# Second layer's projections: layer norm of batch 0 in the expert stage, q and k rows strided over 96 partitions, fills and the second load moved

**Profile.** One profiled execution on the slowest core, in us unless ns is written; L12 is line 12 of the kernel. 1 busy time (PEld: TensorE's weight loads), 2 busy tenths in 40 slices (PEclk: granted clock), 3 DMA queues, 4 the chain that ended last, 5 costly groups with the idle time before them and its releaser, 6 DMA issues. The chain is left out here.

```text
span 1458.6 us, 18522 instructions
## 1 busy us (share of the span) xinstructions
PE 1275.3 (87%) x6040; PEld 884.8 (61%) x6040; DVE 819.5 (56%) x1759; ACT 583.3 (40%) x1092; POOL 477.0 (33%) x337
## 2 busy tenths in 40 slices
PE   4999769999999999999995728999998668989897
PEld 4866658888888788888874602323332246868565
DVE  4455654444444344444447258777776466878545
ACT  1322333333333333333333512766677343434342
POOL 2200335556556455655642410111111022222100
PEclk8999669999999999999996855999999888999779
DMA  4010124343342434334310780444441201110001
GB/s 142 1 44 1 56 69 127 102 123 102 108 118 76 127 101 120 107 105 121 101 40 1 161 149 1 59 60 60 67 54 29 82 0 45 44 44 12 0 0 58
DMA packets 49438, 102.68 MB, mean 70 GB/s; under 512 B 8789, under 2 KB 21845, under 8 KB 49373
## 3 DMA queue, kind: packets, MB, share of 16 engines
q1 hardware_dynamic: 49372, 101.87, 29.1%
HBM read 88.52 MB, written 8.93 MB: 67 GB/s over the span
## 5 line engine op out<-in xcount | busy, mean ns | idle before, releaser
L907 DVE TENSOR_TENSOR d_prod<-d_silu,ps 128x512 f32<-128x512 f32 x132 | 90.8, 688 | 252.8 <-ACT d_silu L862 249.9
L1364 DVE CUSTOM_DVE_ANT_0 parts<-ps,causal 128x128 f32<-128x128 f32 (+7 forms) x256 | 183.2, 755 | 45.3 <-PE ps L1270 43.4
L951 POOL TENSOR_TENSOR d_inter<-d_prod,d_wbc 128x512 f32<-128x512 f32 x132 | 198.2, 1516 | 20.7 <-DVE d_prod L907 13.3
L941 POOL TENSOR_TENSOR d_w_lo<-raw,d_w_hi 128x768 fp32r<-128x768 f32 x66 | 122.0, 1850 | 231.0 <-ACT d_w_hi L838 230.9
L899 DVE TENSOR_TENSOR d_i_lo<-d_inter,d_i_hi 128x512 fp32r<-128x512 f32 x132 | 156.1, 1182 | 65.7 <-ACT d_i_hi L844 65.7
L772 PE MATMUL ps<-h_hi,d_w_hi 128*128 128x512 f32 x528 | 166.7, 396 | 5.5 <-POOL d_w_lo L941 4.7
L772 PE MATMUL ps<-h_lo,d_w_hi 128*128 128x512 f32 x528 | 166.1, 395 | 0.0
L772 PE MATMUL ps<-h_hi,d_w_lo 128*128 128x512 f32 x528 | 166.0, 395 | 0.0
L1344 ACT ACTIVATE xn<-ps 128x512 f32<-128x512 f32 (+3 forms) x256 | 114.1, 509 | 94.2 <-PE ps L1287 91.4
L1270 PE MATMUL ps<-qk 96*128 96x512 bf16 (+3 forms) x288 | 88.7, 378 | 53.3 <-PEq L1039 26.9
L838 ACT CAST d_w_hi<-raw 128x768 fp32r<-128x768 f32 x66 | 54.9, 833 | 198.6 <-PE ps L785 196.8
(11 more groups left out here) (260 smaller groups left out, 2200.2 us busy)
## 6 DMA issues: line engine op xcount, KB each, us to landing
d_wbc<-router_weights_t SPq DMA_DIRECT2D x132, 256.0 KB, 3.8
raw<-in_moe SPq DMA_DIRECT2D x66, 384.0 KB, 4.1
qk<-qk_parts SPq DMA_DIRECT2D x72, 128.0 KB, 7.5
qk_parts<-parts SPq DMA_DIRECT2D x16, 384.0 KB, 3.4
raw<-in_mlp SPq DMA_DIRECT2D x16, 384.0 KB, 3.1
h_t<-qk_parts SPq DMA_DIRECT2D x24, 128.0 KB, 6.7
x_tok<-in_x SPq DMA_DIRECT2D x4, 512.0 KB, 8.2
h_hi<-raw SPq DMA_DIRECT2D x32, 64.0 KB, 8.8
```

The costliest lines, as they stand in the source:

```text
L907: nc.vector.tensor_tensor(prod[:, s % 3, :], sg[:, s % 3, :], ps[:, 2 * (s % 2) + 1, :], ALU.mult).then_inc(s_t, 1)
L941: nc.gpsimd.tensor_tensor(w_lo[:, slot, :], raw[:, slot, :], w_hi[:, slot, :].bitcast(F32), ALU.subtract).then_inc(s_wlo, 1)
L951: nc.gpsimd.tensor_tensor(inter[:, s % 3, :], prod[:, s % 3, :], wbc[:, s // 2, (s % 2) * GW:(s % 2 + 1) * GW], ALU.mult).then_inc(s_int, 1)
L1364: nc.vector.tensor_tensor_reduce(masked[:, at % 3, 0:k], ps[:, bank:bank + 2, :].rearrange("p a n -> p (a n)")[:, 0:k], causal[:, SEQ - k: ...
```

**Starting point.**

| | before |
|---|---|
| time, median of 3 runs | 1463.74 us (1461.89 to 1465.89) |
| the profiled execution | 1460.38 us, span 1458.6 us |
| TensorE busy | 1275.3 us (87%) |
| VectorE busy | 819.5 us (56%) |
| ScalarE busy | 583.3 us (40%) |
| GpSimd busy | 477.0 us (33%) |
| qk <- qk_parts, 72 transfers | 128 KB each, 7.5 us from issue to landing |
| h_t <- qk_parts, 24 transfers | 128 KB each, 6.7 us |
| qk_parts <- parts, 16 transfers | 384 KB each, 3.4 us |

**Task.**

```python
x = x + gb * _L0_ffn_ref(h, ...)          # 64 experts, top 8, and a shared one
...                                        # modulation columns of layer 1
h = _layernorm(x, axis=-1) * (1 + ca) + sa
# _L1_attn_ref: 16 heads of 16
q = (x @ W_query).reshape(b, n, NUM_HEADS, HEAD_DIM).transpose(0, 2, 1, 3)
k = (x @ W_key).reshape(b, n, NUM_HEADS, HEAD_DIM).transpose(0, 2, 1, 3)
v = (x @ W_value).reshape(b, n, NUM_HEADS, HEAD_DIM).transpose(0, 2, 1, 3)
scores = jnp.einsum('bhqd,bhkd->bhqk', q, k)
scores = jnp.where(causal, -jnp.inf, scores)
attn = jax.nn.softmax(scores / jnp.sqrt(jnp.float32(HEAD_DIM)), axis=-1)
ctx = jnp.einsum('bhqk,bhkd->bhqd', attn, v)
x = x + ga * (ctx.transpose(0, 2, 1, 3).reshape(b, n, D_OUT) @ W_out + b_out)
```

**Patch.** Layer norm of groups 0 and 1 is done in units 60 to 65 of batch 1 of the expert stage: statistics at 60 and 61, powers at 61 and 62, rows at 63 and 64. The projections' block normalises groups 2 and 3 at its start. A head dimension's row of part i goes to partition r + i + 6d, where it went to 16(r + i) + d. Load 1 moves into the next block, ahead of load 2. The ones of slots 0 and 1 are written in two halves behind the differences of groups 0 and 1; those of slot 2 by GpSimd; the causal mask in the projections' block.

```diff
--- before.py
+++ after.py
@@ -132,7 +132,8 @@
             for t in range(4 * g, 4 * g + 4):
                 last = nc.vector.tensor_scalar(xn[:, t, :], x_tok[:, t, :], mv[:, t, 0:1], rstd[:, t:t + 1],
                                                ALU.subtract, ALU.mult)
-            last.then_inc(ready, 1)
+            if ready is not None:
+                last.then_inc(ready, 1)
 
         def ln_transposes(g, bank):
 
@@ -172,6 +173,17 @@
                 tick.inc(ins)
                 engine.wait_ge(tick.sem, tick.n)
             return link
+
+        def chain_maker(name):
+
+            tick = Tick(sem(name))
+
+            def on(engine):
+                def link(ins):
+                    tick.inc(ins)
+                    engine.wait_ge(tick.sem, tick.n)
+                return link
+            return on
 
         def mod_columns(layer, wmod, out, chunks):
 
@@ -678,7 +690,7 @@
                         back(g)
 
 
-        def ffn(tag, layer, pairs, w_ap, weighted, raw_in, side=None):
+        def ffn(tag, layer, pairs, w_ap, weighted, raw_in, side=None, ahead=None):
 
 
 
@@ -930,6 +942,10 @@
                                 step(b, u, u % 6)
                                 if side:
                                     side[1](dve, b * units + u)
+                                if ahead and b:
+                                    if u == units - 6:
+                                        dve.wait_ge(s_add, TB)
+                                    ahead[0](dve, u - (units - 6))
                             inter_lo(b, units - 1, (units - 1) % 6)
                         add_back(BATCH - 1)
 
@@ -972,8 +988,25 @@
                                                   it * 32 + 32 * (b * n_slot[(s // 2) % 3] + s // 6 + 1))
                             for u in range(HEAD + 6 * loops, units):
                                 straight(b, u)
-
-        ffn("d", 0, PAIRS0, a["moe"], True, raw_in_moe)
+                                if ahead and b:
+                                    ahead[1](pool, u - (units - 6))
+
+        e_ln = chain_maker("e_ahead")
+
+        def next_ln_dve(dve, n):
+
+            link = e_ln(dve)
+            if n < GB:
+                ln_stats(n, link)
+            elif 3 <= n < 3 + GB:
+                ln_rows(dve, n - 3, None, 2)
+
+        def next_ln_pool(pool, n):
+
+            if 1 <= n < 1 + GB:
+                ln_pool(pool, 2, (n - 1,))
+
+        ffn("d", 0, PAIRS0, a["moe"], True, raw_in_moe, None, (next_ln_dve, next_ln_pool))
 
         recycle(kept)
 
@@ -1012,6 +1045,7 @@
             mrow = sb(vst, "mrow", [3 * HQ * TB, P], BF16)
             parts = sb(vst, "parts", [P, 4, 3, GW], BF16)
             part1, part2, part3 = [parts[:, :, n, :] for n in range(3)]
+            causal = sb(vst, "causal", [P, SEQ])
             qk_in = [sem(f"f_qk{i}") for i in range(3)]
             s_sts = [sem(f"e_st{i}") for i in range(4)]
 
@@ -1021,7 +1055,7 @@
                 rows = qk_dram.rearrange("w n (u d) t -> w n d u t", d=HD)
                 for r, n in ((0, 3), (3, 2), (5, 1)):
                     for i in range(n):
-                        at = slice((r + i) * HD, (r + i + 1) * HD)
+                        at = slice(r + i, KR, 6)
                         sp.dma_start(qs[slot][at, :, :],
                                      rows[0, i, :, v * HQ:(v + 1) * HQ, :]).then_inc(qk_in[slot], 16)
                         sp.dma_start(ks[slot][at, :, :],
@@ -1046,8 +1080,6 @@
                                 for i in range(4):
                                     sp.wait_ge(s_sts[i], 16 * 2)
                                 load_qk(sp, 0)
-                            if j == 10:
-                                load_qk(sp, 1)
                             sp.wait_ge(s_p3, j + 1)
                             sp.dma_start(qk_dram[w, :, b * D + m * P:b * D + (m + 1) * P, col:col + GW]
                                          .rearrange("n p c -> p n c"), parts[:, j % 4]).then_inc(s_sts[j % 4], 16)
@@ -1082,30 +1114,29 @@
                     @block.vector
                     def _(dve):
                         link = chain("e_dve", dve)
-                        ln_stats(0, link)
-                        ln_stats(1, link)
-                        ln_rows(dve, 0, s_ln, 2)
-                        ln_rows(dve, 1, s_ln, 2)
+                        for g in range(GB, NG):
+                            ln_stats(g, link)
+                        for g in range(GB, NG):
+                            ln_rows(dve, g, s_ln, 2)
                         nc.vector.memset(vs[:, :, :, HD:], 1.0)
-                        nc.vector.memset(qk[KR:KM, 1, :, :], 1.0)
                         for g in range(NG):
-                            if g + 2 < NG:
-                                ln_stats(g + 2, link)
-                                ln_rows(dve, g + 2, s_ln, 2)
                             for j in range(4 * g, 4 * g + 4):
                                 dve.wait_ge(s_p1, j + 1)
                                 if j >= 4:
                                     dve.wait_ge(s_p3, j - 3)
                                 nc.vector.tensor_tensor(rest[:, j % 4, :], ps[:, 2 + j % 4, :], part1[:, j % 4, :],
                                                         ALU.subtract).then_inc(s_rest, 1)
+                            if g < GB:
+                                nc.vector.memset(qk[KR:KM, 1, g * HQ:(g + 1) * HQ, :], 1.0)
+                            if g == GB:
+                                nc.vector.memset(causal[:, 0:SEQ - P], 0.0)
+                                nc.vector.tensor_copy(causal[:, SEQ - P:SEQ], mask_s)
 
                     @block.gpsimd
                     def _(pool):
-                        ln_pool(pool, 2, range(2))
+                        ln_pool(pool, 2, range(GB, NG))
                         low_h(pool, 0, s_h).then_inc(s_hlo, 1)
                         for g in range(NG):
-                            if g + 2 < NG:
-                                ln_pool(pool, 2, (g + 2,))
                             if g + 1 < NG:
                                 low_h(pool, g + 1, s_h).then_inc(s_hlo, 1)
                             for j in range(4 * g, 4 * g + 4):
@@ -1115,7 +1146,6 @@
 
                     @block.tensor
                     def _(pe):
-                        pe.wait_ge(s_ln, 1)
                         ln_transposes(0, 0).then_inc(s_lnt, 1)
                         for g in range(NG):
                             pe.wait_ge(s_h, g + 1)
@@ -1130,7 +1160,8 @@
                                                              h_hi[:, k, g * GW:(g + 1) * GW],
                                                              start=n == 0 and k == 0, stop=False)
                             if g + 1 < NG:
-                                pe.wait_ge(s_ln, g + 2)
+                                if g + 1 >= GB:
+                                    pe.wait_ge(s_ln, g + 2 - GB)
                                 ln_transposes(g + 1, 0).then_inc(s_lnt, 1)
                             pe.wait_ge(s_hlo, g + 1)
                             for w in range(2):
@@ -1188,7 +1219,6 @@
 
                 hmax = sb(st, "hmax", [P, 2, HQ * TB])
                 hrest = sb(st, "hrest", [P, HQ * TB])
-                causal = sb(st, "causal", [P, SEQ])
                 masked = parts[:, :, :, :].rearrange("p a n c -> p (a n c)").bitcast(F32).rearrange("p (a n) -> p a n", n=SEQ)
 
                 cx = raw[:, :, :].rearrange("p q n -> p (q n)")[:, 0:2 * SEQ].rearrange("p (a n) -> p a n", a=2)
@@ -1220,6 +1250,7 @@
                                     sp.dma_start(dst[at, k, b * SEQ:(b + 1) * SEQ].bitcast(F32),
                                                  cx[r:r + HD, v % 2, :]).then_inc(s_cst[v % 2], 16)
 
+                        load_qk(sp, 1)
                         for i in range(4):
                             sp.wait_ge(s_sts[i], 16 * NG)
                         load_qk(sp, 2)
@@ -1238,6 +1269,8 @@
 
                     @block.gpsimd
                     def _(pool):
+                        nc.gpsimd.memset(ks[2][KR:KM, :, :], 1.0).then_inc(s_fill, 1)
+                        pool.wait_ge(s_fill, 1)
                         for v in range(NV):
                             for n in diagonal:
                                 at = v * NTI + n
@@ -1373,7 +1406,7 @@
 
                             def link(ins, k):
                                 ins.then_inc(s_dch, 1)
-                                dve.wait_ge(s_dch, 3 * v + k + 2)
+                                dve.wait_ge(s_dch, 3 * v + k + 1)
 
                             dve.wait_ge(s_mx, place[v, HQ * TB - 1] + 1)
                             if v:
@@ -1383,10 +1416,6 @@
                             link(nc.vector.tensor_copy(part[1], hrest[:, :]), 2)
                             nc.vector.tensor_tensor(part[2], hrest[:, :], part[1], ALU.subtract).then_inc(s_mp, 1)
 
```

(4 more changed lines are left out.)

**After the run.** Run time went down by 2.2%.

The changed kernel took 1431.12 us (median of four, 1427.7 to 1432.7), the one before 1462.82 us in the same rounds: a ratio of 0.9777, 95% interval 0.9757 to 0.9797, 31.7 us less by the medians.

The account below looks back on a forecast made before the run. TensorE bounds most of the kernel, but where the change acts it waits for VectorE, then the DMA queue. Gains of 10.5 + 13 + 1 + 3.5 = 28 us give 1436 us, between 1428 and 1446.

Parts of the forecast that it names:

- Start of the stage: Between expert stage and projections: norm of batch 0 moved ahead gains about 4.5 us, earlier first difference about 6; 10.5 together.
- Hand-over to the maxima: After the projections' last store: VectorE's 3.47 us fill, all on the path, goes to GpSimd; 3.5 us gained.
- Loads among the stores: Second half of the projections, DMA engines full: taking the second load out saves about 13 us, spreading the first 1.
- the spread: First load over 96 partitions takes some 8 us, not 13; only 1 counted, as ScalarE's and VectorE's work then limits.
- Nothing is given back later: In the attention after the projections: none of the 28 us is lost again, as TensorE and VectorE bound it.
- The norm's extra instructions in the last expert units: End of the expert stage: the extra norm work may cost a few tenths of a us.
- The strongest rival: Strided partitions make a load twice as slow, about 25 us; stores and late loads queue, about 1468 us; slower: chance 0.02.

**Why the prediction was right, and which terms were off.**

The forecast was 1436 us (1428 to 1446), 28 us gained; the kernel took 1431.1 us, 31.7 less, inside the range. In the profiled executions the stretch from the last add-back of the expert stage to the first maximum shrank from 92.4 to 58.2 us. The main cause lies in this stretch alone, and two things share it about equally. With packed rows and the second load back among the stores, all else changed, the stretch was 17.0 us longer: that is the DMA queue, which no longer keeps the stores of the projections waiting. The other 17.1 us are norm and fills: VectorE no longer keeps the projections and the maxima waiting.

**Start of the stage, forecast 10.5 us: right, measured 12.2.** The first difference on VectorE came 17.9 us after the add-back, in place of 30.1. The forecast gave 4.5 us of it to the norm ahead of the first transposes, which came 5.35 us earlier, and 6 to the fill and the norm of the third group, which had stood on VectorE in front of the difference. With the norm alone put back the difference came 6.2 us later, with the fills alone put back 7.6 us later.

**Hand-over to the maxima, forecast 3.5 us: right.** With the fills back, VectorE filled for 3.47 us after the last store had landed, and the first maximum waited for it. Fills at both places cost 12.45 us of the stretch in all.

**Loads among the stores, forecast 14 us, measured 16.7: mechanism right, the spread mis-sized.** The step gave 13 us to taking the second load out from among the stores and 1 us to the spread. With packed rows and the load early, all else changed, the stretch behind the first difference was 16.7 us longer. In the order of the forecast, moving the load while rows are packed gave 11.6 us of it, near the 13, and the spread on top of that 5.1 us in place of 1. With the load alone put back the stretch was 7.1 us longer (the kernel took 1439.6 us). The step that failed is the reason given for the 1 us, that the engines' own work would hide what the faster first load gives. It didn't: with packed rows and the load moved ScalarE still waited 11.8 us for stores to free its buffers, with strided rows 7.2.

**The sum.** The stretch gained 34.15 us where the forecast had 28: 1.7 more at the start, 1.4 less for the second load, 4.1 more for the spread, and 1.8 more behind the first difference for norm and fills (5.25 us there, of which 3.47 are the last fill). That the kernel's time came within 5 us of the forecast owes something to luck: in the profiled executions the attention took back 3.8 us.

The packed loads had moved 108 GB/s in the trace of before with the engines 0.88 busy, and in the attention the same 106 GB/s took 0.89 of the engines' time packed and 0.41 strided. So a load to 16 adjacent partitions was held by where it lands, not by its bytes. The Trainium skill, page SBUF — State Buffer, section "Door 1: The DMA port swizzle", says that a transfer's rate goes by how many of 16 ports its partitions reach, and gives 104 GB/s for partitions 0 to 15, which reach 4. By that rule, 108 GB/s agrees, and so does the halved engine time when the rows stand on 32 partitions. By the same rule rows on 96 partitions, which reach more ports still, would gain again. Their transfers landed in 2.7 us beside 3.1, but the engine time stayed the same, 0.41 beside 0.42, and here the measurement decides.

**"Nothing is given back later": not borne out, and not a cost of the layout.** In the profiled executions the attention took 248.7 us in place of 244.9. TensorE's granted clock rose from half to full 11 us after the first exponential, where it had risen after 7 us before, and it fell to half again in the last four heads (0.91 in the mean of 20 us), behind a pause of 2.4 us in which TensorE waited for the last maxima. All eight profiled kernels have that pause. Three fell to half clock behind it and had attentions of 247.5 to 248.7 us; five did not and had 243.7 to 244.9 us, among them two with strided rows. So the loss goes with the clock. Whether it comes and goes between executions of the same kernel isn't shown, as each kernel was profiled once. This scatter of up to 5 us is the likely reason why packing the rows again moved the median by 1.6 us only (1432.7 us), though it lengthened the stretch before the maxima by 5.1 us behind the first difference. The Trainium skill, page TensorE: Matmul & The Clock Gate, section "What's actually happening", says that the clock is either half or full and that the same kernel meets a different number of slow matmuls from run to run. The rows agree on the two levels, 0.50 and 1.00 in windows of 1 us; unlike falls they show between kernels, not between executions of one.

**What stayed open.** The norm's extra instructions in the last expert units were forecast at a few tenths. The add-back began at 768.0 to 770.9 us over eight kernels, with the norm there or not (769.2 and 770.9 without), so nothing of that size can be seen. Nor is it settled where about 1.3 us of the fills' cost lie, or why the clock fell in some kernels and not in others.

**The strongest rival, 1468 us, did not come.** It had strided partitions make a load twice as slow; they made its transfers land in 2.7 us in place of 7.5.

**What to carry to other kernels.**

Where a transfer's engines are busy and its rate is low, look at how many partitions it writes and how they lie: 16 adjacent rows cost twice the engine time of the same rows on every second partition. Behind that waits the issue, 0.60 us each here, so transfers that are needed later belong behind those that free a buffer now. Terms that act on one wait may not be added, or taken for hidden: load order and row layout cost 7.1 and 5.1 us when put back singly and 16.7 us together. And a fill that is free at a new place is so only as long as nothing else is moved back beside it: with the norm put back it came between, and the second group's differences started 5.7 us after their cast.

**What the runs showed of the hardware that was not expected.**

- The issue of a transfer to 16 strided partitions took 0.60 us on the queue, to 16 adjacent ones 0.43 us, at the same 128 KB. The twelve issues of a load thus take longer while its landing gets faster.
- Every second of 32 partitions was nearly as good as every sixth of 96: 0.42 and 0.41 of the engines' time at 106 GB/s, 0.89 when packed; transfers landed in 3.1 and 2.7 us.
- The norm on VectorE stretches beside GpSimd: four row operations (128 x 256) took 3.39 us while GpSimd computed `h_lo`, and 1.38 us where it didn't.
- The same pause of TensorE, 2.44 us in the same code, was followed by a fall to half clock in three of eight profiled kernels and by full clock in five.
- With the fills put back the profiled execution took 1437.5 us and the four others 1444.1 to 1446.0. Where two explanations are some 5 us apart, stretches of the trace decide better than one time.
